# Output rows of two units summed in one PSUM bank, and VectorE's queue reordered around the output product

### Which function is being tuned?

```python
n = _layer_norm(x, ln1_g, ln1_b)
x = x + _attention(n, n, a1_wq, a1_wk, a1_wv, a1_wo, a1_bo)            # self: 512 keys
n = _layer_norm(x, ln2_g, ln2_b)
x = x + _attention(n, context, a2_wq, a2_wk, a2_wv, a2_wo, a2_bo)      # cross: 154 keys

def _attention(x, ctx, wq, wk, wv, wo, bo):
    ...
    attn = jax.nn.softmax(jnp.einsum('bhid,bhjd->bhij', q, k) * SCALE, axis=-1)
    out = jnp.einsum('bhij,bhjd->bhid', attn, v)
    return out.transpose(0, 2, 1, 3).reshape(B, N, INNER) @ wo + bo
```

### What was edited?

Output rows (o, p) are made once per duo instead of once per unit: for each 128 rows, two matmuls, one per unit, add up in the same bank (start on the first, stop on the second), and one row addition on VectorE takes the sum. The names of these turns now count duos, and the waits follow. In VectorE's queue the output product of a unit (out1) moves to the head of its step; turns whose name begins with o, p, v or V at the head of the list are taken next, and the others, the low parts of keys and queries among them, behind the step's maxima. In the cross attention the output rows p come ahead of K, Q and V in the step's turns. Six transposes for normalisations move by one to six steps.

```diff
--- before.py
+++ after.py
@@ -52,9 +52,9 @@
          7: ("0Q_0_4",), 8: ("0VB",), 9: ("0qm",), 10: ("0VT",), 11: ("0Q_1_0",), 12: ("0VW",), 13: ("0V_1",),
          14: ("0Vt_1",), 15: ("0Q_1_1",), 16: ("0Q_1_2",), 17: ("0Q_1_3",), 18: ("0Q_1_4",), 21: ("T_0",), 28: ("F_0",),
          29: ("x_0_0",), 30: ("x_0_1",), 35: ("n1_m_0",), 36: ("n1_t_0",), 37: ("k_0",), 38: ("q_0",)}
-AT_SELF = {8: ("T_1",), 16: ("F_1",), 17: ("x_1_0",), 20: ("x_1_1",), 28: ("n1_m_1",), 29: ("n1_t_1",),
-           56: ("n2_m_0",), 57: ("n2_t_0",), 76: ("K_0",), 77: ("Q_0",), 78: ("V_0",)}
-AT_CROSS = {10: ("n2_m_1",), 11: ("n2_t_1",), 30: ("n3_m_0",), 31: ("n3_t_0",)}
+AT_SELF = {8: ("T_1",), 16: ("F_1",), 17: ("x_1_0",), 20: ("x_1_1",), 30: ("n1_m_1",), 31: ("n1_t_1",),
+           62: ("n2_m_0",), 63: ("n2_t_0",), 76: ("K_0",), 77: ("Q_0",), 78: ("V_0",)}
+AT_CROSS = {11: ("n2_m_1",), 13: ("n2_t_1",), 31: ("n3_m_0",), 33: ("n3_t_0",)}
 LAST_TURNS = ("n3_m_1", "n3_t_1")
 
 
@@ -70,20 +70,26 @@
     u, j = divmod(z, 4)
     if u + 1 < UNITS and j < 2:
         names.append(f"{'kq'[j]}_{u + 1}")
+    if u % 2 and 0 <= u - 3 < UNITS and j >= 2:
+        names.append(f"o_{(u - 3) // 2}_{j - 2}")
     if u < UNITS and u % 2 == 0 and j >= 2:
         names.append(f"v_{u // 2}_{j - 2}")
-    if 0 <= u - 2 < UNITS and j >= 2:
-        names.append(f"o_{u - 2}_{j - 2}")
     names += AT_SELF.get(z, ())
     w = z - CROSS_AT
     if w >= 0:
         c, odd = divmod(w, 2)
+        if (c + odd) % 2 == 0 and 0 <= c - 4 + odd < UNITS:
+            names.append(f"p_{(c - 4 + odd) // 2}_{1 - odd}")
+        names += AT_CROSS.get(w, ())
         if c + 1 < UNITS:
             names += [f"V_{c + 1}"] if odd else [f"K_{c + 1}", f"Q_{c + 1}"]
-        if 0 <= c - 3 + odd < UNITS:
-            names.append(f"p_{c - 3 + odd}_{1 - odd}")
-        names += AT_CROSS.get(w, ())
     return names
+
+
+def added(z):
+
+    kinds = [n[0] in "opvV" for n in turns1(z)] + [False]
+    return kinds.index(False)
 
 
 def turns():
@@ -391,7 +397,7 @@
                     load_raw(("q", "k", "v"), "a1", m, raw_in)
                 if u % 2 and 3 <= (u + 3) // 2 <= DUOS:
                     m = (u + 3) // 2
-                    ready(sp, f"o_{2 * m - 5}_1")
+                    ready(sp, f"o_{m - 3}_1")
                     load_out("a1", m - 1)
                 if u == 15:
                     load_kv2(0)
@@ -401,7 +407,7 @@
                 if u == 17:
                     sp.wait_ge(wx_split, 4)
                     load_raw(("q",), "a2", 1, rawx_in)
-            ready(sp, f"o_{UNITS - 3}_1")
+            ready(sp, f"o_{DUOS - 2}_1")
             load_out("a2", 0)
             sp.wait_ge(t1_made, STEPS1)
             ff1 = A["L1_xattn_ff_w1"]
@@ -414,9 +420,9 @@
                 load_kv2(m)
                 sp.wait_ge(wx_split, 4 * m)
                 load_raw(("q",), "a2", m, rawx_in)
-                ready(sp, f"o_{UNITS - 1}_1" if m == 2 else f"p_{2 * m - 5}_1")
+                ready(sp, f"o_{DUOS - 1}_1" if m == 2 else f"p_{m - 3}_1")
                 load_out("a2", m - 1)
-            ready(sp, f"p_{UNITS - 5}_1")
+            ready(sp, f"p_{DUOS - 3}_1")
             load_out("a2", DUOS - 1)
             rows = out.rearrange("b (t p) c -> p (b t) c", p=P)
             for k in range(NT // 2):
@@ -821,6 +827,8 @@
 
             def out2(c):
                 act.wait_ge(m2_made, 2 * c + 2)
+                if c % 2 == 0:
+                    ready(act, f"p_{c // 2 - 1}_1" if c else f"o_{DUOS - 1}_1")
                 copy(oT[:, c % 2, :], bank[5]).then_inc(o_ready, 1)
 
             def gelu(f):
@@ -1061,9 +1069,9 @@
                     dve.wait_ge(bias_added, 1)
                     add_rows(name, b * QT + 2 * half)
                 elif kind in "op":
-                    u, half = int(at[0]), int(at[1])
-                    b = u // PAIRS
-                    if u % PAIRS == 0 and half == 0:
+                    m, half = int(at[0]), int(at[1])
+                    b = m // (DUOS // 2)
+                    if m % (DUOS // 2) == 0 and half == 0:
                         dve.wait_ge(bias_added, nth(1 if kind == "o" else 2, b) + 2)
                     add_rows(name, b * QT + 2 * half)
                 elif kind in ("n1", "n2", "n3"):
@@ -1186,11 +1194,11 @@
 
             for z in range(CROSS_AT + LAST2):
                 w = z - CROSS_AT
-                if z >= 1:
-                    for name in turns1(z - 1):
-                        after_turn(name)
                 if z >= 10 and z % 4 == 2 and z < STEPS1 + 10:
                     out1((z - 10) // 4)
+                if z >= 1:
+                    for name in turns1(z - 1)[:added(z - 1)]:
+                        after_turn(name)
                 if z % 4 == 0 and 4 <= z <= STEPS1:
                     inverse1(z // 4 - 1)
                 if 1 <= w <= STEPS2:
@@ -1203,6 +1211,9 @@
                     max1(z)
                 if 0 <= w < STEPS2:
                     max2(w)
+                if z >= 1:
+                    for name in turns1(z - 1)[added(z - 1):]:
+                        after_turn(name)
                 if z == 6:
                     tail_sums(1)
                 if z == 8:
@@ -1223,7 +1234,7 @@
                 if z in (24, 25):
                     norm_apply(1, z - 24)
                 if z in (47, 48):
-                    norm_stats(0, z - 47, f"o_{PAIRS - 1}_{z - 47}")
+                    norm_stats(0, z - 47, f"o_{DUOS // 2 - 1}_{z - 47}")
                 if z == 49:
                     norm_var(0)
                 if z == 51:
@@ -1231,7 +1242,7 @@
                 if z in (52, 53):
                     norm_apply(0, z - 52)
                 if w in (4, 5):
-                    norm_stats(1, w - 4, f"o_{UNITS - 1}_{w - 4}")
+                    norm_stats(1, w - 4, f"o_{DUOS - 1}_{w - 4}")
                 if w == 5:
                     norm_var(1)
                 if w == 7:
@@ -1240,7 +1251,7 @@
                 if w == 8:
                     norm_apply(1, 1)
                 if w in (24, 25):
-                    norm_stats(0, w - 24, f"p_{PAIRS - 1}_{w - 24}")
+                    norm_stats(0, w - 24, f"p_{DUOS // 2 - 1}_{w - 24}")
                 if w == 25:
                     norm_var(0)
                 if w == 27:
@@ -1262,7 +1273,7 @@
             for name in turns1(CROSS_AT + LAST2 - 1):
                 after_turn(name)
             for half in range(2):
-                norm_stats(1, half, f"p_{UNITS - 1}_{half}")
+                norm_stats(1, half, f"p_{DUOS - 1}_{half}")
             norm_var(1)
             hidden(1)
             norm_refine(3, 1)
@@ -1443,12 +1454,13 @@
                 pe.matmul(ps, high, nTl[:, cols], start=False, stop=False)
                 return pe.matmul(ps, third, nT3[:, cols], start=False, stop=True)
 
-            def project(ps, unit):
+            def project(ps, m, half):
 
                 for j in range(2):
-                    t = slice((2 * unit[1] + j) * P, (2 * unit[1] + j + 1) * P)
-                    ins = pe.matmul(ps[:, j * C:(j + 1) * C], oT[:, unit[0] % 2, t],
-                                    wo[:, unit[0] // 2 % 2, unit[0] % 2, :], start=True, stop=True)
+                    t = slice((2 * half + j) * P, (2 * half + j + 1) * P)
+                    for i in range(2):
+                        ins = pe.matmul(ps[:, j * C:(j + 1) * C], oT[:, i, t], wo[:, m % 2, i, :], start=(i == 0),
+                                        stop=(i == 1))
                 return ins
 
             def put(name):
@@ -1536,12 +1548,11 @@
                         pe.matmul(o, nTl[:, cols], wh["v"][:, m % 2, :], start=False, stop=False)
                         ins = pe.matmul(o, nT3[:, cols], w3["v"][:, m % 2, :], start=False, stop=True)
                 elif kind in "op":
-                    u, half = int(at[0]), int(at[1])
+                    m, half = int(at[0]), int(at[1])
                     if half == 0:
-                        pe.wait_ge(o_ready, u + 1 + (UNITS if kind == "p" else 0))
-                        m = u // 2
+                        pe.wait_ge(o_ready, 2 * m + 2 + (UNITS if kind == "p" else 0))
                         pe.wait_ge(wo_in[m % 2], 16 * (m // 2 + 1 + (DUOS // 2 if kind == "p" else 0)))
-                    ins = project(ps, (u, half))
+                    ins = project(ps, m, half)
                 elif kind == "K":
                     c = int(at[0])
                     pe.wait_ge(kv_in[c // 2 % 2], 32 * (c // 4 + 1))
```

### What did one profiled run look like?

The page is one execution under the profiler, slowest core; times in us unless marked ns, Lnnn a source line. Parts: engine busy times, 40 slices in busy tenths (PEclk is TensorE's granted clock), DMA queues, the critical chain, the costliest instruction groups (busy, mean ns, idle before and its releaser), DMA issues.

```text
span 702.9 us, 15423 instructions
## 1 busy us (share of the span) xinstructions
PE 648.0 (92%) x5412; PEld 460.9 (66%) x5412; DVE 471.8 (67%) x1327; ACT 430.5 (61%) x1366; POOL 191.5 (27%) x338
## 2 busy tenths in 40 slices
PE   6999999987999998998998999999998999989997
PEld 4788999864546554555555555556776777767785
DVE  3786788966776876676786677664665556765552
ACT  5677797846656665665665566644555666656541
POOL 2020034412340322023040301101455555545300
PEclk9999999999999998999998999998998999999999
DMA  4200011010212120203122123115110111110001
GB/s 107 21 1 2 1 41 49 2 50 4 63 21 59 23 66 16 65 17 65 21 70 49 28 53 73 39 17 155 55 54 11 54 55 54 53 45 12 10 1 37
DMA packets 55640, 28.44 MB, mean 40 GB/s; under 512 B 28658, under 2 KB 52782, under 8 KB 55566
## 3 DMA queue, kind: packets, MB, share of 16 engines
q1 hardware_dynamic: 55566, 27.47, 16.0%
HBM read 26.71 MB, written 0.74 MB: 39 GB/s over the span
## 4 chain that ended last, share of the span: by engine, by line
PE 69%; ACT 12%; DVE 11%; issue 6%; POOL 0%; SPq 0%; DMA 0%; DVEq 0%; ACTq 0%
PE bank L1637 9%; PE bank L1610 8%; PE bank L1450 7%; PE bank L1602 6%; PE bank L1431 6%; ACT pr L795 5%; PE bank L1652 4%; DVE nmax L1156 3%; PE bank L1685 3%; ACT P L812 2%; PE bank L1680 2%; PE bank L1559 2%; PE bank L1441 2%; PE bank L1408 2%; PE bank L1435 2%
## 5 line engine op out<-in xcount | busy, mean ns | idle before, releaser
L795 ACT ACTIVATE pr<-bank,nmax 128x512 f32<-128x512 f32 x160 | 108.6, 684 | 108.1 <-DVE nmax L1156 106.1
L1637 PE MATMUL bank<-pT,vS 128*64 128x512 f32 x320 | 89.3, 636 | 21.4 <-issue 12.2
L1156 DVE TENSOR_REDUCE nmax<-bank 128x1 f32<-128x512 f32 x160 | 102.5, 682 | 4.5 <-PE bank L1602 2.8
L812 ACT ACTIVATE P<-bank,nmax 128x154 f32<-128x154 f32 x160 | 60.2, 389 | 38.2 <-DVE nmax L1174 37.6
L533 POOL TENSOR_TENSOR P<-P,rden 128x616 f32<-128x616 f32 x40 | 48.6, 1214 | 113.1 <-DVE rden L1161 113.1
L1036 DVE TENSOR_TENSOR X<-X,bank 128x320 f32<-128x320 f32 x84 | 40.7, 485 | 44.2 <-PE bank L1450 40.0
L1450 PE MATMUL bank<-w_o,oT 128*128 128x160 f32 x320 | 62.0, 317 | 5.7 <-DVE kL L1087 5.1
L1450 PEld LDWEIGHTS bank<-w_o,oT 128*128 128x128 f32 x320 | 47.4, 195 | 30.2 <-issue 16.4
L681 ACT ACTIVATE P<-bank,nmax 128x150 f32<-128x150 f32 x160 | 59.7, 395 | 4.3 <-DVE sta L956 4.3
L1610 PEld LDWEIGHTS bank<-ident,pr 64*128 64x128 f32 x1280 | 47.1, 141 | 23.2 <-issue 18.8
L1431 PE MATMUL bank<-GV,PT 128*128 128x162 f32 x320 | 60.6, 311 | 0.8 <-DVE sta L970 0.7
(11 more groups left out here) (265 smaller groups left out, 1595.5 us busy)
## 6 DMA issues: line engine op xcount, KB each, us to landing
R<-recips SPq DMA_DIRECT2D x40, 128.0 KB, 3.4
w_o<-in_L_xattn_a_wo SPq DMA_DIRECT2D x20, 160.0 KB, 2.5
raw_q<-in_L_xattn_a_wq SPq DMA_DIRECT2D x20, 128.0 KB, 2.9
wkx<-in_L_xattn_a_wk SPq DMA_DIRECT2D x10, 256.0 KB, 2.8
wvx<-in_L_xattn_a_wv SPq DMA_DIRECT2D x10, 256.0 KB, 3.5
rawt_q<-in_L_xattn_a_wq SPq DMA_DIRECT2D x60, 32.0 KB, 2.4
raw_k<-in_L_xattn_a_wk SPq DMA_DIRECT2D x10, 128.0 KB, 2.1
raw_v<-in_L_xattn_a_wv SPq DMA_DIRECT2D x10, 128.0 KB, 2.1
```

The lines of the kernel that those rows point to most:

```text
L795: act.activation(pr[:, u % 2, h, j, :], score_bank(s), ACT.Exp, bias=nmax[:, u % 2, h, j:j + 1], accum_out=den[:, u % 2, h, j:j + 1]).then ...
L812: ins = act.activation(P2[:, w % 3, i, 0:T], bank[s % 3][:, j * T:(j + 1) * T], ACT.Exp, bias=nmax2[:, w % 3, i:i + 1], accum_out=den2[:, ...
L1156: dve.tensor_reduce(nmax[:, u % 2, h, j:j + 1], score_bank(s), AX.X, ALU.max, negate=True)\
L1637: ins = pe.matmul(bank[5][64 * h:64 * h + 64, :], vS[:, m % 2, k, lo:lo + 64], pT[:, y % 2, h, :, :, :].rearrange("p t f q -> p (t f q)"), ...
```

### How fast was the old version?

| what | value |
|---|---|
| time, median of 3 runs | 702.75 us (699.17 to 703.12) |
| profiled execution | 704.94 us, span 702.9 us |
| TensorE matmul busy | 648.0 us (92%) |
| VectorE / ScalarE / GpSimd busy | 471.8 / 430.5 / 191.5 us |
| chain that ended last | TensorE 69%, ScalarE 12%, VectorE 11%, issue 6% |
| granted TensorE clock, mean | 0.978 |

### What happened to the run time?

Change in run time: -4.2%.

The changed kernel takes 672.97 us (median of 4 runs, 669.63 to 675.16) against 702.93 us (699.17 to 704.52): ratio 0.9577, 95% interval 0.9522 to 0.9632, so 30 us less. The profiled execution after took 669.63 us with a span of 667.9 us.

The account below looks back on a forecast made before the run. TensorE was taken to set the pace, with about 20 us to win at most in the self attention and 8.6 us idle in the cross attention. 702.75 - 17 - 2 = 684 us, between 677 and 695.

Parts of the forecast that it names:

- TensorE as the limit of the self attention, and the output product as what it waits for: Self attention: values products wait for bank 5, emptied by VectorE's output product; moving that first gives back 16 to 18 us.
- The sum: Whole kernel: 702.75 us less 17 us in the self attention and 2 us in the cross attention, giving 684 us.
- 1.0 us of idle, 20 times: Self attention: TensorE idles 1.0 us once per unit before the values products; the whole line sat idle 21.4 us.
- The row additions are off the path in the self attention: Summed rows remove 40 row additions of 485 ns (19 us) from VectorE, which is off the path there.
- Low parts go behind the maxima: VectorE's queue: low parts, needed a step or more later, go behind the maxima; counted within the 16 to 18 us.
- 2 us in the cross attention: Cross attention: output rows put first escape the wait behind low keys (5.7 us idle) in half the steps; 2 us.
- queries would then wait for the row addition: Cross attention: with output rows put first, the queries wait a little for the row addition instead.
- The way to the slow side, late low parts that hold the turn banks: Both attentions: late keys and queries stall TensorE about 1 us per unit, 40 us against 19 won: 724 us; slower 0.05.

### Why was the prediction right in direction and too small?

The prediction was 684 us (677 to 695); the kernel takes 673 us, below the range.

- **TensorE as the limit of the self attention, and the output product as what it waits for: right, and the main cause of the gain.** The values product of each unit waited for a bank that VectorE emptied behind a queue of other work. In the changed kernel with the low parts left ahead of the maxima, only the output product was moved between the tail and the head of VectorE's step: the self attention took 316.9 us and 298.7 us, 18.2 us apart at the same loss to the clock, and the kernel went from 0.9865 to 0.9603 of the time before. The prediction gave this 16 to 18 us. Alone in the kernel before, the same move was worth less: 11.7 us of that stage, net of the time lost to the clock, and 13.5 us of the whole.
- **The sum: the step that failed.** It took 17 us of idle time in the self attention and 2 us in the cross attention from 702.75 us, and put the slower clock behind a stall at nothing. For the same reason it bounded what could be won in the self attention by TensorE's idle time there, about 20 us; that stage came down by 28.1. TensorE's idle time did fall by about what the sum says, 22.2 us over the whole of the profiled executions; but its busy time for the same matmuls fell by another 12.8 us, because the granted clock rose from a mean of 0.978 to 0.999. Before, five idle spells of 1.7 to 3.3 us each had a stretch at 1.2 GHz that began near their end or within 1.2 us behind them; a sixth, of 1.9 us, had none. The time lost to the clock (the sum, over time, of 1 minus the granted clock) was 15.3 us in the two attentions; after, none there. With three stalls of 2.9 us put back into the changed kernel it took 692.7 us, 19.7 more, where the stalls' own length is 8.7 us. In its profiled execution each of the three was followed by a slow stretch, 6.8 us lost, and 5.1 us more were lost in two other places. The signs stood in the trace before: a mean clock of 0.978, and a values product of 1.97 us beside the usual 1.08 right behind a stall of 3.25 us. The Trainium skill's page "TensorE: Matmul & The Clock Gate", Part 1, says that the engine's default is half rate and that activity releases it. This trace agrees: 1.00 ahead of the 3.25 us stall, 0.50 behind it and 1.00 again after some 7 us of work.
- **How the 30 us divide.** The granted clock differs between executions (0.992 to 0.999 in the changed kernel's, 0.977 to 0.990 in those before), so the median owes less to it than the profiled pair does: of the 30 us, about 20 are the stages net of the time lost to the clock (19.6 + 1.1 + 0.9 in the first attention, less 1.3 in the feed-forward), and some 10 are left for the clock. The clocks of all executions agree: on average 12.1 us were lost in 13 of the kernel before and 2.7 in the four of the changed one.
- **"1.0 us of idle, 20 times": a misreading of the lines.** The 21.4 us before the values products were 18 waits, 15 of them of at most 1.0 us, one of 1.4 and two of 3.2 us; the slow clock followed the two long ones. TensorE's waits in the kernel before (us in total, times, longest):

```profile
PE bank L1637 <- issue: 12.2, 10, 3.2
PE bank L1637 <- DVE oT L1143: 9.2, 8, 3.2
```

- **"The row additions are off the path in the self attention": half right.** With the output product still late, summed rows and moved transposes shortened that stage by only 0.4 us net of the clock. With it first, they mattered: it is 302.2 us net without them and 295.3 with them, 6.9 us. Which of the two does it was not separated; the moved transposes alone gave nothing (705.2 us).
- **"Low parts go behind the maxima" as part of the gain: hardly.** With them left ahead of the maxima the kernel takes 0.9603 of the time before, against 0.9577 (the intervals overlap for the most part). Behind the maxima they gain 1.0 us net of the clock in the self attention and cost 4.0 in the cross attention (170.1 us with them ahead, 174.1 with them behind). They also take away a stall of 2.1 us at the start of the self attention, which all five kernels with the low parts ahead have, each with a slow stretch behind it; with that counted the stage is 4.4 us shorter (298.7 to 294.3). Two of the three kernels with the low parts behind still had a slow stretch near there, so this gain is not a sure one.
- **2 us in the cross attention: about right net, by a longer way.** Net of the clock it went from 175.2 to 174.1 us. The idle time ahead of the output rows went from 5.7 us, nearly all of it for the low keys, to 0.9, and the late low parts gave most of the gain back: with them ahead of the maxima the stage took 170.1 us, and with VectorE's whole old queue 172.3. That queries would then wait for the row addition, as predicted, is seen in the chain of the kernel after (start us, us, what); TensorE, busy with keys meanwhile, stood idle for only 0.05 us of it:

```profile
571.92 1.10 PE bank L1462 x8
573.05 0.50 DVE X L1044
573.55 0.04 issue
573.59 0.50 PE bank L1452
```

- **The way to the slow side, late low parts that hold the turn banks:** seen, but small. The longest wait of a turn for a low part is 1.0 us, 2.9 us in all before the queries of the self attention and 2.2 us before other turns, far from the 40 us feared.

### What carries over to other kernels?

When a kernel is bound by TensorE, price a long stall at its own length plus the slow stretch that may stand behind it: read the granted clock around the stall, and the length of the first matmuls after it. Put what frees a bank for the bound engine at the head of the freeing engine's queue, ahead of work that waits for a third engine; that one move was worth 18 us here beside the summed rows and moved transposes, and 12 us without them. Moving one cause of a stall away can leave the next in line just as long, as the moved transposes showed, so test the parts together and not only one by one.

### What did the runs show of the hardware?

In the eight profiles TensorE's clock fell to 1.2 GHz near the end of each of the eight idle spells of 2.2 to 3.3 us, or within 1.4 us behind it. Of the six spells of 2.0 to 2.2 us five were followed by a slow stretch, and of the 32 between 1.2 and 2.0 us ten, within 2.0 us. The length alone doesn't settle it: in the kernel before, the wait of the output rows for the low keys was 1.88 us at 536 us, with a slow stretch behind it, and 1.90 us at 629 us, with none. The 1.0 us spell that came once per unit before was not followed by one, but one kernel's clock fell behind spells of 0.9 and 0.7 us that came close together. The slow stretches lasted some 3.4 to 7 us, and the clock often fell only after TensorE was already at work again. They don't sit in the same places in every kernel, and two kernels lost 3.4 us in the first attention, which none of the edits touches; why was not looked into.
